# z transposed by DMA from the fourth phase on, and the sums of exp(k) made by GpSimd

## The edit

Phases 0 to 2 (PET = 3) keep their transposes on TensorE. From phase 3 on the SyncE queue issues one DMA transpose for each 128-token tile, SBUF to SBUF, from ztm into zfm; TensorE's transposes and ScalarE's copies of Tp fall away there. The columns of zfm begin 16 columns in (LEAD), and the last column of the block before lies in the lead. The norms of a phase that follows an attention phase are all made within that phase's tanh loop; other phases keep two norms early. The mu multiplications for r run one step ahead of the exponentials. GpSimd makes the seven additions of exp(k) per attention phase, and the sum's matmul comes one chunk later. rden moves from ztm[0] to the fourth quarter of an X slot, so that the gates use three quarters in turn. The identity lies in the buffer of wot, whose load waits until the last transpose of phase 2.

```diff
+LEAD = 16
+PET = 3
+def n_early(p):
+    return 2 if p < NPH and not is_attn(p - 1) else 0
...
-    zfm = [sb(f"zfm{s}", [128, 8 * (BLK + 1)], BF16) for s in range(2)]
+    zfm = [sb(f"zfm{s}", [128, 8 * (LEAD + BLK)], BF16) for s in range(2)]
...
     def gate(p, j):
-        o = BLK * (j % 4)
+        o = BLK * (j % 3)
-    rden = ztm[0][:].bitcast(F32)
+    def rden_of(p):
+        return X[slot_no(p, 0)][:].bitcast(F32)[:, 3 * BLK:4 * BLK]
...
     # tensor_program, k_stage
-                if j % 2 == 1 and 0 < p < NPH - 1:
+                if j % 2 == 1 and 0 < p < PET - 1:
                     transposes(p + 1, j // 2)
     # tensor_program, attn
-                if i == 0:
-                    t_.wait_ge(vE, 7 * (ai + 1))
+                if i == 1:
+                    t_.wait_ge(gE, 7 * (ai + 1))
...
     # vector_program, attn
             for j in range(8):
-                v.wait_ge(aK, 8 * p + j + 1)
-                if j == 1:
...
-                    v.tensor_add(es_, ek(0), ek(1)).then_inc(vE, 1)
-                if j > 1:
-                    v.wait_ge(vE, 7 * ai + j - 1)
-                    v.tensor_add(es_, es_, ek(j)).then_inc(vE, 1)
                 mix(p, 2, j)
...
     # scalar_program
+        def tile_transposed(n):
+            if n < 4 * PET:
+                s_.wait_ge(sT, n + 1)
+            else:
+                s_.wait_ge(sTd[n % 2], 16 * ((n - 4 * PET) // 2 + 1))
         def norm(p, t):
...
             if n >= 2:
-                s_.wait_ge(sT, n - 1)
+                tile_transposed(n - 2)
...
+        def column_kept(p):
...
+            if p < PET:
+                s_.wait_ge(aEv, 4 * p + 4)
+            else:
+                tile_transposed(4 * p + 2)
+                tile_transposed(4 * p + 3)
+            s_.wait_ge(aZ, 2 * p + 1)
+            s_.copy(z[:, :, k:k + 1],
+                    z[:, :, LEAD + BLK - 1:LEAD + BLK]).then_inc(aZ, 1)
         def mu_z(p, m, cc):
             if cc == 0:
-                s_.wait_ge(aZ, 4 * p + 4)
+                if m == 0:
+                    column_kept(p)
...
-        def after_k(p, j):
+        def after_relu(p, j):
...
+            elif j == 1:
                 norm(q, 2)
-            elif j == 6:
+            elif j == 4:
                 norm(q, 3)
             elif j == 7:
-                evict_z(q, 3)
+                column_before(q)
     # scalar_program, attn
+            mu_z(p, 2, 0)
             for j in range(8):
...
                 s_.activation(ek(j), bank(f0 + j), AF.Exp).then_inc(aK, 1)
-                mu_z(p, 2, j)
-                after_k(p, j)
+                if j < 7:
+                    mu_z(p, 2, j + 1)
             for j in range(8):
                 s_.wait_ge(sAr, 8 * ai + j + 1)
-                if j >= 4:
-                    s_.wait_ge(vG, 8 * ai + j - 3)
+                if j >= 3:
+                    s_.wait_ge(vG, 8 * ai + j - 2)
...
+                elif j >= 2 and j < 6:
+                    norm(q, j - 2)
+                elif j == 6:
+                    column_before(q)
...
     # gpsimd_program, attention phases
+                for j in range(1, 8):
+                    g.wait_ge(aK, 8 * p + j + 1)
+                    if j == 1:
...
+                        g.tensor_add(es_, ek(0), ek(1)).then_inc(gE, 1)
+                    else:
+                        g.wait_ge(gE, 7 * ai + j - 1)
+                        g.tensor_add(es_, es_, ek(j)).then_inc(gE, 1)
...
+            if p == 1:
+                g.wait_ge(sT, 4 * PET)
+                weight("wot", 0, 8)
     # sync_program
+        def transposed(p, t):
+            if p < PET or p >= NPH:
+                return
+            n = 4 * p + t
+            if t == 0:
+                y.wait_ge(vX, 8 * mix_no(p - 1))
+                y.wait_ge(aM, 8 * mix_no(p - 1))
+                y.wait_ge(aZ, 2 * p - 2)
+            y.wait_ge(aN, n + 1)
+            y.dma_start_transpose(
+                z3[seq_of(p)][:, :, LEAD + 128 * t:LEAD + 128 * (t + 1)],
+                ztm[n % 2][:]).then_inc(sTd[n % 2], 16)
+        def stored(p, t):       # the store and the next load of before
...
         for p in range(NPH):
+            for t in range(n_early(p + 1), 4):
+                transposed(p + 1, t)
             if p % 6 < 4:
-                continue
+                for t in range(n_early(p + 2)):
+                    transposed(p + 2, t)
+            else:
+                stored(p, 0)
+                stored(p, 1)
+                transposed(p + 2, 0)
+                stored(p, 2)
+                transposed(p + 2, 1)
+                stored(p, 3)
```

More of the change, by code:

```diff
@@ L113, in _build_nc @@
     S = sb("S", [128, BLK + 1], F32)
-    idb = sb("idb", [128, 128], BF16)
     two = sb("two_s", [128, 128], F32)
@@ L123, in _build_nc @@
     scar = [small[:, 107 + 9 * s:116 + 9 * s] for s in range(2)]
-    zl_all = sb("zlast", [128, 48], BF16)
-    zlast = [zl_all[:, 8 * k:8 * k + 8] for k in range(6)]
+    idb = w_sb["wot"][:, 0:128]
     G = [ps(f"G{k}", [128, 2 * BLK], F32) for k in range(RING // 2)]
@@ L192, in _build_nc @@
     sT = sem("z_transposed")
+    sTd = [sem("z_transposed_even"), sem("z_transposed_odd")]
     sK = sem("k_chunk")
@@ L205, in _build_nc @@
     aN = sem("z_normed")
-    aZ = sem("z_evicted")
+    aEv = sem("z_evicted")
+    aZ = sem("z_before")
     aM = sem("mu_z")
@@ L214, in _build_nc @@
     vX = sem("mixed")
-    vE = sem("ek_sum")
     vDs = sem("den_steps")
@@ L223, in _build_nc @@
     gR = sem("rstd")
+    gE = sem("ek_sum")
     gOne = sem("tanh_and_one")
@@ L273, in transposes @@
             if n > 0:
-                t_.wait_ge(aZ, n)
+                t_.wait_ge(aEv, n)
             z = ztm[n % 2]
@@ L278, in transposes @@
                 last = t_.transpose(Tp[:, cc * 128:(cc + 1) * 128],
-                                    z[:, cc * 128:(cc + 1) * 128], idb[:])
+                                    z[:, cc * 128:(cc + 1) * 128], idb)
             last.then_inc(sT, 1)
@@ L395, in vector_program @@
         v.tensor_scalar(omu, sml[:, 0:40], -1.0, 1.0, ALU.mult, ALU.add)
-        v.memset(zl_all[:], 0.0)
+        for s in range(2):
+            v.memset(z3[s][:, :, 0:LEAD], 0.0)
         v.memset(small[:, 107:125], 0.0)
@@ L424, in mix @@
             x = xslot(p, m)[:, cc, :]
-            v.scalar_tensor_tensor(x, z3[seq_of(p)][:, cc, 0:BLK],
+            v.scalar_tensor_tensor(x, z3[seq_of(p)][:, cc,
+                                                    LEAD - 1:LEAD + BLK - 1],
                                    omu_ap(p, m, cc), x, ALU.mult,
@@ L467, in attn @@
             f0 = fill_no(p) + 8
-            es_ = S[:, 0:BLK]
             sx = S[:, 0:BLK]
@@ L471, in attn @@
             ewb = ew.broadcast_to([128, BLK])
+            rden = rden_of(p)
             for j in range(8):
-                v.wait_ge(aK, 8 * p + j + 1)
-                if j == 1:
-                    if ai > 0:
-                        v.wait_ge(vNu, 8 * ai)
-                    v.tensor_add(es_, ek(0), ek(1)).then_inc(vE, 1)
-                if j > 1:
-                    v.wait_ge(vE, 7 * ai + j - 1)
-                    v.tensor_add(es_, es_, ek(j)).then_inc(vE, 1)
                 mix(p, 2, j)
@@ L570, in norm @@
             if n >= 2:
-                s_.wait_ge(sT, n - 1)
-            if t == 0 and p >= 2 and is_attn(p - 2):
-                s_.wait_ge(gQ, 8 * attn_no(p - 2) + 8)
+                tile_transposed(n - 2)
             s_.activation(ztm[n % 2][:], rtile(p, t), AF.Identity,
@@ L579, in evict_z, with column_before @@
         def evict_z(p, t):
+            n = 4 * p + t
+            if t == 0 and p >= 2:
+                s_.wait_ge(vX, 8 * mix_no(p - 1))
+                s_.wait_ge(aM, 8 * mix_no(p - 1))
+                s_.wait_ge(aZ, 2 * p - 2)
+            tile_transposed(n)
+            s_.copy(z3[seq_of(p)][:, :,
+                                  LEAD + 128 * t:LEAD + 128 * (t + 1)],
+                    Tp[:].rearrange("p (cc t) -> p cc t",
+                                    cc=8)).then_inc(aEv, 1)
+        def column_before(p):
             if p >= NPH:
                 return
[L582 to L595, removed]
+            z = z3[seq_of(p)]
+            k = (p % 6) // 2
+            if p >= 2:
+                s_.wait_ge(vX, 8 * mix_no(p - 1))
+                s_.wait_ge(aZ, 2 * p - 2)
+            s_.copy(z[:, :, LEAD - 1:LEAD], z[:, :, k:k + 1]).then_inc(aZ, 1)
+        def column_kept(p):
+            z = z3[seq_of(p)]
+            k = (p % 6) // 2
+            if p < PET:
[6 more added lines that the diff above has]
+                    z[:, :, LEAD + BLK - 1:LEAD + BLK]).then_inc(aZ, 1)
         def mu_z(p, m, cc):
@@ L605, in mu_z @@
             s_.activation(xslot(p, m)[:, cc, :],
-                          z3[seq_of(p)][:, cc, 1:BLK + 1], AF.Identity,
+                          z3[seq_of(p)][:, cc, LEAD:LEAD + BLK], AF.Identity,
                           scale=mu_ap(p, m, cc)).then_inc(aM, 1)
```

(68 more changed lines are left out.)

## The program it belongs to

```python
def ffn(x):                      # 8 batches, T = 2048, C = 1024 in its setup
    x_prev = shift_by_one_token(x)
    xr = mu_r * x + (1 - mu_r) * x_prev
    xk = mu_k * x + (1 - mu_k) * x_prev
    r = sigmoid(xr @ W_r.T)
    k = xk @ W_k.T
    return r * (square(relu(k)) @ W_v.T)

def attn(x):                     # 16 heads of 64
    k, v, r = (mixed(x) @ W.T for W in (Wk, Wv, Wr)); r = sigmoid(r)
    # per token and head:
    #   num = sa + exp(u + k) * v      den = sb + sum_d exp(u + k)
    #   sa  = ew * sa + exp(k) * v     sb  = ew * sb + sum_d exp(k)
    return (r * num / den) @ Wo.T

x = x + 0.5 * ffn(layernorm(x))  # x: 16 x 2048 x 1024, float32
x = x + attn(layernorm(x))
x = x + 0.5 * ffn(layernorm(x))
```

## Baseline

| | |
|---|---|
| median of 3 runs | 1284.21 us (1282.6 to 1363.63) |
| profiled execution | 1285.62 us, span of its slowest core 1284.1 us |
| busy of the span | TensorE (PE) 1190.4 us (93%), DVE 946.4 (74%), ScalarE (ACT) 724.8 (56%), GpSimd (POOL) 321.5 (25%) |
| chain that ended last | PE 66%, DVE 14%, issue 10%, ACT 8% |
| stores of 512 KB (out<-R), issue to landing | 2.7 us (median of 32) |
| FFN k chunks (L296, fwkt_s) | 1024 matmuls, 240.4 us busy: 1.88 us for a chunk of eight |
| DMA engines | 50 MB moved in all; nearly idle between the loads and stores of a block |

### Profiler output for the unedited kernel

The page is one execution under the profiler, slowest core; times in us unless marked ns, Lnnn a source line. Parts: engine busy times, 40 slices in busy tenths (PEclk is TensorE's granted clock), DMA queues, the critical chain, the costliest instruction groups (busy, mean ns, idle before and its releaser), DMA issues.

```text
span 1284.1 us, 19535 instructions; the slowest of 8 cores (1279.5 to 1284.1 us)
## 1 busy us (share of the span) xinstructions
PE 1190.4 (93%) x5904; PEld 552.6 (43%) x5904; DVE 946.4 (74%) x1507; ACT 724.8 (56%) x1044; POOL 321.5 (25%) x476
## 2 busy tenths in 40 slices
PE   2899998989999998989999999898999999989898
PEld 1444443444444443434444444343444444444443
DVE  3567897976765889896667678988766767989743
ACT  5656637374576645546645764645566566373731
POOL 5610342511011152430011016161101103425100
PEclk9999998999999999999999999899999999999999
DMA  9993000003200000001230000000222000000011
GB/s 189 184 165 57 1 1 1 1 5 128 99 34 1 1 1 1 1 1 58 75 132 1 1 1 1 1 1 1 105 77 82 1 1 1 1 1 2 1 66 66
DMA packets 17812, 49.60 MB, mean 39 GB/s; under 512 B 2224, under 2 KB 2352, under 8 KB 17712
## 3 DMA queue, kind: packets, MB, share of 16 engines
q1 hardware_dynamic: 9648, 33.68, 7.5%
q0 software_dynamic: 8064, 14.68, 7.5%
HBM read 46.26 MB, written 16.78 MB: 49 GB/s over the span
## 4 chain that ended last, share of the span: by engine, by line
PE 66%; DVE 14%; issue 10%; ACT 8%; POOL 1%; DMA 0%; DVEq 0%; ACTq 0%; SPq 0%; POOLq 0%
PE G L296 27%; PE G L309 17%; PE G L311 17%; DVE S L520 4%; PE Tp L278 4%; DVE G L526 3%; DVE X L425 3%; ACT ztm L575 2%; ACT X L605 2%; ACT zfm L590 2%; ACT E L629 1%; DVE R L533 1%; DVE small L525 1%; DVE small L413 1%; DVE small L414 1%
## 5 line engine op out<-in xcount | busy, mean ns | idle before, releaser
L425 DVE SCALAR_TENSOR_TENSOR X<-zfm,small,X 128x512 bf16<-128x512 bf16 x448 | 318.0, 746 | 50.8 <-ACT X L605 50.4
L605 ACT ACTIVATE X<-zfm,sml_s 128x512 bf16<-128x512 bf16 x448 | 287.3, 710 | 22.4 <-PE G L296 22.4
L296 PE MATMUL G<-X,fwkt_s 128*128 128x512 bf16 x1024 | 240.4, 388 | 4.8 <-DVE X L425 4.2
L575 ACT ACTIVATE ztm<-R,small 128x1024 bf16<-128x1024 f32 x96 | 118.7, 1237 | 152.6 <-POOL small L728 152.6
L309 PE MATMUL G<-fwvt_s,E 128*128 128x512 bf16 x512 | 195.2, 381 | 0.0
L311 PE MATMUL G<-fwvt_s,E 128*128 128x512 bf16 x512 | 195.0, 381 | 0.0
L311 PE MATMUL G<-fwrt_s,X 128*128 128x512 bf16 x512 | 194.7, 380 | 0.0
L309 PE MATMUL G<-fwrt_s,X 128*128 128x512 bf16 x512 | 194.7, 380 | 0.0
L722 POOL TENSOR_SCALAR small<-small 128x1 f32<-128x1 f32 x96 | 24.3, 253 | 680.4 <-DVE small L416 674.5
L296 PEld LDWEIGHTS G<-X,fwkt_s 128*128 128x128 bf16 x1024 | 100.2, 100 | 123.9 <-issue 19.6
L450 DVE SCALAR_TENSOR_TENSOR E<-E,G 128x1024 f32<-128x1024 f32 x64 | 78.1, 1220 | 99.8 <-PE G L311 99.8
(11 more groups left out here) (59 smaller groups left out, 1416.0 us busy)
## 6 DMA issues: line engine op xcount, KB each, us to landing
R<-x SPq DMA_DIRECT2D x32, 512.0 KB, 3.5
out<-R SPq DMA_DIRECT2D x32, 512.0 KB, 2.7
fwkt_s<-fwkt POOLq DMA_DIRECT2D x8, 256.0 KB, 9.9
fwrt_s<-fwrt POOLq DMA_DIRECT2D x8, 256.0 KB, 18.9
fwvt_s<-fwvt POOLq DMA_DIRECT2D x8, 256.0 KB, 28.5
wkt_s<-wkt POOLq DMA_DIRECT2D x8, 256.0 KB, 17.8
wvt_s<-wvt POOLq DMA_DIRECT2D x8, 256.0 KB, 27.4
wrt_s<-wrt POOLq DMA_DIRECT2D x8, 256.0 KB, 35.7
```

The source lines that it names most:

```text
L296: last = t_.matmul(bank(f), w3[name][:, j, 128 * cc:128 * (cc + 1)], x[:, cc, :], start=cc == 0, stop=cc == 7)
L425: v.scalar_tensor_tensor(x, z3[seq_of(p)][:, cc, 0:BLK], omu_ap(p, m, cc), x, ALU.mult, ALU.add).then_inc(vX, 1)
L575: s_.activation(ztm[n % 2][:], rtile(p, t), AF.Identity, bias=rn[n % 4][:, 1:2], scale=rn[n % 4][:, 0:1]).then_inc(aN, 1)
L605: s_.activation(xslot(p, m)[:, cc, :], z3[seq_of(p)][:, cc, 1:BLK + 1], AF.Identity, scale=mu_ap(p, m, cc)).then_inc(aM, 1)
```

## A guess before measuring

The prediction took TensorE, busy 93% of the span, to bound the kernel: 1284 less 55 us of transposes and 20 us of waits gives 1209 us; it forecast 1210 us, range 1175 to 1295.

## On the chip

The kernel now needs 1.2% less time.

| | before | after |
|---|---|---|
| median | 1283.93 us (4 runs, 1282.6 to 1363.63) | 1268.64 us (4 runs, 1266.85 to 1399.75) |
| ratio | | 0.988, 95% interval 0.9857 to 0.9902 |
| span of the slowest core in the profile | 1284.1 us | 1265.3 us |
| mean granted clock of TensorE on that core | 0.980 | 0.969 |

A forecast was written before the change was run, and what follows sets the result against it.

The forecast's parts named there:

- Transposes off TensorE, 55 us, "all on the path": k stages: 84 of 96 tiles' transposes leave TensorE, 84/96 of 63.3 us busy, claimed to save 55 us, all on the path.
- Waits ahead of transposes, half of 40 us: TensorE's idle time ahead of transposes: about 40 of 67.7 us can go; half counted, 20 us, as DVE has little slack.
- GpSimd keeps up with the exponentials.: Attention phases: a GpSimd addition takes about 1269 ns, less than a chunk's 1.9 us, so moving the additions adds no time.
- The sum's matmul comes a chunk later anyway: Attention phases: the matmul of the exponentials' sum runs one chunk later, so GpSimd's additions have time; no cost counted.
- the forecast's other side: 21 phases: DMA transposes of 10 us or more, one after another, cost 6 us each, giving 1335 us; slower by over 2%: 0.17.

## Review

### Why the forecast of 1210 us was too low

**The main cause.** The prediction took 55 us of transposes and 20 us of waits off TensorE as time, and put what the change does to the other engines at nothing. The kernel took 1268.64 us, not 1210, because two things outside TensorE cost about 60 us (by the spans of the profiles 35.5 and 21.5, together 59.5). First, DVE sets the length of each pair of attention phases (from the v chunks of phase 8 to the last mix for phase 9 it took 72.5 us, with the additions left out 63.4), and its load there did not shrink: the additions of exp(k), 39 us, left it, but the mixes (DVE's step that finishes the operands X) that met them on GpSimd went from 744 to 1557 ns, 48 times, which is 39 us too; DVE was busy 946.4 us before and 948.2 after. Second, DVE waited for loads of R that came late: 32.7 us in all (4.7 before), 25.0 of them in the FFN phases 5, 11 and 17 and the ones behind them, 6, 12 and 18 (0.4 before). With a plain copy in place of each DMA transpose the kernel took 1268.9 us; with the additions left out as well 1229.3, and with the stores of all blocks but the last left out too 1207.2, within 2 us of the forecast sum of 1209. That it comes so near is partly chance: that kernel leaves out work which the sum had not taken off. And that 1268.64 lies in the stated range was luck: the only way to a longer time that the prediction named, slow DMA transposes, did not come.

**Transposes off TensorE, 55 us, "all on the path".** This step failed: near in size, wrong in place. A k stage that waits for nothing fell from 16.1 to 13.8 us, so four tiles cost 2.3 us and the 21 phases 48. In the FFN phases that came through, with the waits around them: the FFN phases 4, 5, 7 and their like gained 40 us together. In the attention phases it came to nothing: the k, v and r stages of a second attention phase (3, 9, 15, 21) took 51.9 us before and 52.9 after, because TensorE, done earlier with k, waits ahead of the r chunks for X. Put back on DVE, with copies for the transposes, the additions leave it at 51.5; with no additions at all it is 46.6.

**Waits ahead of transposes, half of 40 us.** TensorE idled 67.7 us ahead of its transposes; the prediction let 20 of them go, since DVE, busy 128.8 us of a stretch of 160, should take over the rest. In the FFN phases that was about right: of their 40 us, 17 are more than the shorter k stages. In the attention phases the profile before was misread. The stretch of 160 us holds one attention phase, the last 19 us of another, and one and a half FFN phases; from the v chunks of phase 8 to the last mix for phase 9 DVE was busy 61.7 of 69.4 us. And the waits of TensorE for zfm and ztm are named for ScalarE, but in the second attention phases ScalarE itself waited, for GpSimd's steps, and these for DVE's statistics. In the kernel before, phase 9, on ScalarE, GpSimd and TensorE (the bracket holds the idle time and what ended it):

```profile
500.31 1.24 ACT L575 ACTIVATE ztm<-R,small 128x1024 bf16<-128x1024 f32 x1 [9.49 <-POOL small L728]
503.85 1.24 ACT L575 ACTIVATE ztm<-R,small 128x1024 bf16<-128x1024 f32 x1 [2.30 <-POOL small L728]
```
```profile
502.37 0.19 POOL L722 TENSOR_SCALAR small<-small 128x1 f32<-128x1 f32 x1 [2.26 <-DVE small L416]
```
```profile
510.87 1.01 PE L278 MATMUL Tp<-idb,ztm 128*128 128x128 bf16 x8 [4.07 <-ACT zfm L590]
```

ScalarE worked without a pause from its second norm to the copy that TensorE waited for. The wait was priced by the engine at its end; followed back, it was DVE's, and it came back under another name (TensorE's wait for X went from 5.1 to 28.1 us).

**"GpSimd keeps up with the exponentials."** The prediction gave the move of the additions no price, because GpSimd is fast enough. It nearly was: the last of the seven additions ended 4.3 us after the last exponential in a first attention phase and 5.7 to 6.9 in a second one, and TensorE waited only 7.0 us in all for the sum. But the price that mattered was not the addition's length on GpSimd, 1262 ns alone and 1516 beside a mix. It was what it does to DVE. Moved alone, in the kernel before, the additions changed the time by 0.13% and left DVE at 950.3 us. In the kernel with copies, putting them back on DVE made it faster by 16 to 20 us: the second part of the change costs time once the first is in place. The Trainium skill says it on the page "SBUF — State Buffer", section "Who interferes with whom": a DVE instruction with two SBUF inputs contends with a GpSimd instruction that reads SBUF. The trace agrees: the mixes (two inputs in SBUF) went to 1557 ns, and DVE's scans and products that take one input from PSUM stayed at 1272 and 750 ns beside GpSimd's gates.

"The sum's matmul comes a chunk later anyway" was taken as free too. DVE waits for that matmul before it scans, before and after the change:

```profile
DVE S L488 <- PE D L360: 12.7, 8, 1.6
```
```profile
DVE S L495 <- PE D L373: 41.4, 8, 5.5
```

The matmul now stands behind two r chunks instead of one, and in a second attention phase the first of them waits for the mixes. Without additions the wait is still 33.4 us, so most of it is no part of the gains above; no run put the matmul back, and what it costs in time stays open.

**The DMA transposes themselves**, feared at 10 us or more, landed in 3.1, and the forecast's other side did not come. But they were put at nothing for the stores and loads beside them, and there a wait came that the prediction did not name. A load follows a store, which follows the residual. Before, a tile was back 6.3 us after its residual and DVE asked for it after 7.5 (medians), so 1.2 us were to spare. In phases 5, 11 and 17 of the changed kernel the tile is back after 10.0 us; DVE still asks after 7.6, for the first tile already after 4.5 (7.1 before). On SyncE's queue the third and fourth store stand behind a DMA transpose that waits for its norm, and leave 1.4 to 2.9 us after the residual (0.07 in the median before); in these phases the stores land in 4.4 us (2.7) and the loads in 3.9 (3.4). The third tile of phase 11, its residual, then the transpose, store and load on SyncE, then DVE's wait:

```profile
646.07 1.22 DVE L470 SCALAR_TENSOR_TENSOR R<-E,R 128x1024 f32<-128x1024 f32 x1
```
```profile
648.81 1.22 SPq L847 DMA_TRANSPOSE zfm<-ztm  x1
650.13 0.50 SPq L855 DMA_DIRECT2D out<-R  x1
653.40 0.34 SPq L859 DMA_DIRECT2D R<-x  x1
```
```profile
659.69 0.69 DVE L427 BATCH_NORM_STATS2 small<-R 128x6 f32<-128x512 f32 x1 [6.26 <-DMA R<-x]
```

Leaving out the stores, with copies for the transposes, brought phases 6, 12 and 18 from 145.8 to 125.5 us. How much of the lateness is the queue's order and how much the slower landing was not separated.

**The clock.** A part of the loss shows as TensorE at its lower level. In the changed kernel the granted clock was half of full, 1.2 in place of 2.4 GHz, for ten microseconds behind the waits of phase 9, where TensorE had stood idle again and again for X; before, it was 6.8 us in that phase (stretch, us, TensorE's busy time and that of its loads, DVE, ScalarE, GpSimd; then the clock):

```profile
511.60:521.60 10.00, 7.37 (x16) 2.26 (x17) 6.00 (x7) 0.60 (x1) 4.16 (x3) 0.50 0.00 0
```

The mean clock of the slowest core went from 0.980 to 0.969: with the span times what is missing to 1, that is 26 us before and 39 after. With copies in place of the DMA transposes it is 44 us (0.965) and with the additions left out as well 25 (0.980), so up to 20 of the 35.5 us between these two spans are TensorE's clock. How much of it lies on the path was not separated. Without additions and stores the dies stand at 0.988 and 0.989.

### What to carry to other kernels

Before a stage's work is taken off the engine that seems to bind it, follow the waits of that stage back past the engine named last; where they end at a third engine, the gain there is what that engine is relieved of, and no more. Work moved from DVE to GpSimd is priced by what it meets on DVE: look which DVE instructions run at that time and whether both their inputs lie in SBUF. And a transfer that hangs on a chain (residual, store, load, statistics) has a slack, 1.2 us here; read it before, as the time between landing and use, and hold against it what new transfers on the same queue will add.

### What was not expected of the hardware

A DVE mix of 128x512 in bf16 and a GpSimd addition of 128x512 in float32 hold each other up: 744 to 1557 ns in the mean (1770 at most) on DVE, 1262 to 1516 on GpSimd. One of each took 1.65 us, where their durations alone add to 2.01. A DMA transpose of a 128x1024 bf16 tile within SBUF lands in 3.1 us, a plain copy of it in 2.9, and mixes beside the transposes stay at 743 ns. Loads of 512 KB took 4.5 us from GpSimd's queue where the same loads took 3.6 from SyncE's.
